# Moving a block's eight indirect DMAs behind the next low-part split on GpSimd

## The chip, the cores and the metric

The kernel runs on one core of one Trainium2 chip. The metric is the device time of one execution in microseconds (us), with everything from the first load to the last store in it. The kernel before takes 1283.18 us, the median of three runs (1283.1, 1283.18 and 1287.53).

The engines are named as the profile names them: PE is TensorE, DVE is VectorE, ACT is ScalarE, POOL is GpSimd, and SP is SyncE, which issues most of the DMAs. Each runs its own list of instructions in order; they meet only at semaphores.

## The reference

The program is a two-layer network on 4096 nodes of 128 features, in f32. Each layer is a graph part and a feed-forward part, each behind a layer norm and each added to the running x:

```python
x = x + L0_gnn(layernorm(x), adj)          # adj @ (basis-weighted x), + bias, relu
x = x + L0_ffn(layernorm(x))               # slice attention, state-space mixer on 64 slices
x = x + L1_gnn(layernorm(x), x2, adj, adj) # two branches, below
x = x + L1_ffn(layernorm(x))               # mixture of experts, below
```

The change lies in the third line. There the 4096x4096 matrix adj is multiplied with two 4096x128 matrices, the normed x and the weight x2. Each product goes through three 128x128 layers with relu, and a last layer merges the two:

```python
ax = a @ x;  h = ax + (1 + eps) * ax
for i in range(3): h = relu(h @ W[i].T + b[i])
out = concat(h1, h2) @ Wm.T + bm
```

The fourth line sends each node to the two experts (of eight) with the largest router weights:

```python
probs = softmax(xt @ Wr + br);  top_p, top_idx = top_k(probs, 2)
weights = top_p / top_p.sum()
h = gelu((xn * ln_g[e] + ln_b[e]) @ W1[e] + b1[e]);  y = h @ W2[e] + b2[e]
out = sum over the node's two experts of weights * y
```

## The kernel before

**Precision.** The large products run on operands of the type fp32r. The kernel splits each operand into a high part, rounded to that type, and a low part, the rest; one product becomes three matmuls: high by high, high by low, low by high (`mm3`, lines 258 to 260). The high part of adj is `ah`, a rounding copy on ACT (`split_act`, line 239). The low part is `al = raw - ah` (`split_rest`, line 247), on DVE for three units of four and on POOL for every fourth.

**Rounds and units.** adj is read twice, once for each layer. The second reading, pass 2, is in the kernel's middle. It goes in eight rounds (blocks of 512 nodes, `NB`), and each round in 16 units of 128x1024 elements, 512 KB each (`NU`). A unit is 12 matmuls on PE: two steps, each three for x2 and three for the normed x. Units lie in a ring of four buffers (`RING`): `raw`, `ah` and `al` of unit u share the slot u mod 4. The splits run three units ahead (`LEAD`): in slot u of a round, ACT, DVE and POOL work on unit u+3. ACT may write `ah` of a unit only when PE has used the unit four before it (`unit_used`). SP may load a `raw` only when the low part of the unit four before is done. POOL has units 3, 7, 11 and 15. It comes to unit 3 of a round in that round's slot 0, to unit 7 in slot 4, to unit 11 in slot 8 and to unit 15 in slot 12.

**Work between the units.** The work that follows a block's product is cut into pieces and put behind the units of the next round (`post2(slot, b)`, one piece after each unit). On PE, slots 1 to 3 hold the three layers (lines 668 and 669), slot 4 the merge (675, 676), slot 9 and 11 the transposes and the router product, and slot 14 the product that counts the rows of each expert (699 to 703). On DVE slot 8 writes the normed rows to `xs` (line 309), slots 12 and 13 choose the experts, and slot 15 works out each row's place in the slot table and writes it to `sli` (line 1487), which raises `slot_ok`.

**The indirect DMAs.** In slot 15 POOL waits for `slot_ok` and starts eight indirect DMAs, one for each of the two choices and four groups of 128 nodes (line 1712). Each writes 128 rows of 132 f32 from `xs` to the places in `sli` of the slot table `xg` in DRAM: the normed row, its position and its weight. They raise `xg_scat`. DVE waits for that before it writes `xs` again (slot 8 of the next round) and before it writes `sli` again (slot 15). After pass 2 come the last block's pieces without any units to lie between, then the experts, which read the slot table tile by tile.

**What sets the order.** There is no scheduler: each engine's order is the order of the calls, slot by slot, in `pass2` of that engine. On POOL, slot 15's eight DMAs stand ahead of slot 0 of the next round, and slot 0 holds the low part of that round's unit 3. Rounds are counted from 0. On POOL rounds 1 to 6 are a hardware loop (`Fori`); rounds 0 and 7 are written out.

Of the kernel before, what the change touches and what calls it, by code (L numbers as in the profile page):

```python
# [7 lines left out]
U32 = mybir.dt.uint32  # L8
# [9 lines left out]
NB = N // BW  # L18
NT = N // P
TB = BW // P  # L20
# [17 lines left out]
TOPK = 2  # L38
# [15 lines left out]
def build_network(nc, A, out_t, scratch_xn, scratch_w):  # L54
    xg = nc.dram_tensor("scratch_slots", (SPARE + SL, XW), F32).ap()
# [6 lines left out]
    with ctx:  # L62
        sems = {}

        def sem(name):
            if name not in sems:
                sems[name] = ctx.enter_context(nc.semaphore(name))
            return sems[name]
# [245 lines left out]
        def _(sp):  # L314
# [104 lines left out]

            sp.wait_ge(sem("unit_used"), 2 * NU * NB)  # L420
            sp.wait_ge(sem("wt_stored"), 16 * E)
            sp.wait_ge(sem("slot_ok"), NB + 1)
            sp.wait_ge(sem("xg_scat"), 16 * TOPK * TB * NB)
            for i in range(NTILE):
                load_rows(i)
# [17 lines left out]
        def _(pe):  # L443
# [131 lines left out]
            for hb in range(HB):  # L575
                last = nc.tensor.matmul(ps[0:1, 3, hb * P:(hb + 1) * P], hrr[:, hb:hb + 1], ident[:], start=True, stop=True)
            mixer_done(last)
            mixer_after(pe, "slices")
            for h in range(HEADS):
# [3 lines left out]
                last = nc.tensor.matmul(dst, bfx[0:1, h * HP:(h + 1) * HP], rrow[0:1, h * G:(h + 1) * G],  # L583
                                        start=False, stop=True)
            mixer_done(last)
            mixer_after(pe, "st")
            for m in range(6):
                w, c = (P, DI + m * P) if m < 4 else (64, 2 * DI + (m - 4) * 64)
# [3 lines left out]
            for kb in range(4):  # L592
                last = nc.tensor.matmul(ps[:, 3, 0:16], st_t[:, kb, :], hin[:, kb, NIN - 16:NIN], start=(kb == 0), stop=(kb == 3))
            mixer_done(last)

            for kb in range(4):
                last = nc.tensor.matmul(ps[0:64, 4, :], st_t[:, kb, 0:64], hin[:, kb, 0:DI], start=(kb == 0), stop=(kb == 3))
# [5 lines left out]
            for mb in range(4):  # L603
                last = nc.tensor.matmul(ps[0:64, 0, 0:HEADS], xtd[:, mb, 0:64], fcdt[:, mb, :], start=(mb == 0), stop=(mb == 3))
# [4 lines left out]
            for h in range(HEADS):  # L609
                last = nc.tensor.matmul(ps[0:64, 6, h * HP:(h + 1) * HP], mix[:, h, :], xdt[:, h, :], start=True, stop=True)  # L610
            mixer_done(last)
            mixer_after(pe, "gated")
            for b in range(4):
                last = nc.tensor.transpose(ps[:, 2, b * 64:(b + 1) * 64], yy[0:64, b * P:(b + 1) * P], ident[0:64, 0:64])
            mixer_done(last)
            mixer_after(pe, "ygt")
            for ob in range(4):
                for b in range(4):
                    last = nc.tensor.matmul(ps[:, 7, ob * 64:(ob + 1) * 64], hout[:, b, ob * P:(ob + 1) * P], ygt[:, b, :],
                                            start=(b == 0), stop=(b == 3))  # L620
            mixer_done(last)
            mixer_after(pe, "ott")
            for h in range(HEADS):
                o = HP * (h % 2)
                last = nc.tensor.matmul(ps[o:o + G, 3, (h // 2) * D:(h // 2 + 1) * D], ott[o:o + HP, h // 2, :],
                                        outwt[o:o + HP, h // 2, :], start=True, stop=True)
# [37 lines left out]
            def post2(slot, b):  # L664
                if 1 <= slot <= 3:
                    layer = slot - 1
                    pe.wait_ge(sem("g_ok"), 2 * (3 * b + layer) + 2)
                    nc.tensor.matmul(ps[:, 4, :], mlp[:, layer, :], g1[:], start=True, stop=True).then_inc(sem("mlp_ps"), 1)
                    nc.tensor.matmul(ps[:, 5, :], mlp[:, 3 + layer, :], g2[:], start=True, stop=True).then_inc(sem("mlp_ps"), 1)
                if slot == 4:  # L670
                    pe.wait_ge(sem("g_out"), 2 * b + 2)
                    pe.wait_ge(sem("b1_used"), b + 1)
                    if not isinstance(b, int) or b > 0:
                        pe.wait_ge(sem("slot_ok"), b)
                    nc.tensor.matmul(ps[:, 6, :], mlp[:, 6, :], g1[:], start=True, stop=False)
                    nc.tensor.matmul(ps[:, 6, :], mlp[:, 7, :], g2[:], start=False, stop=True).then_inc(sem("merge_ps"), 1)
                if slot == 5:
                    pe.wait_ge(sem("x3_ok"), b + 1)
                    for q in range(TB):
                        last = nc.tensor.transpose(ps[:, 7, q * P:(q + 1) * P], g2[:, q * P:(q + 1) * P], ident[:])  # L680
                    last.then_inc(sem("x3n_ps"), 1)
                if slot == 9:
                    pe.wait_ge(sem("ld_xn"), b + 1)
                    for q in range(TB):
                        last = nc.tensor.transpose(ps[:, 7, q * P:(q + 1) * P], xs[:, 0, q, 0:D], ident[:])
                    last.then_inc(sem("x3t_ps"), 1)
                if slot == 11:
                    pe.wait_ge(sem("x3t_ok"), b + 1)

                    pe.wait_ge(sem("b1_used"), min(b + 2, NB) if isinstance(b, int) else b + 2)  # L690
                    for q in range(TB):
                        last = nc.tensor.matmul(ps[:, 6, q * E:(q + 1) * E], g2[:, q * P:(q + 1) * P], wr[:], start=True, stop=True)
                    last.then_inc(sem("router_ps"), 1)
                if slot == 14:
                    pe.wait_ge(sem("consts_ok"), 2)
                    pe.wait_ge(sem("sel_ok"), b + 1)
                    if not isinstance(b, int) or b > 0:
                        pe.wait_ge(sem("macc_ok"), b)
                    nc.tensor.matmul(pos(0), upper[:], sel[:], start=True, stop=False, skip_group_check=True)
                    for q in range(TB - 1):  # L700
                        nc.tensor.matmul(pos(q + 1), ones[:], sel[:, q:q + 1, :].to_broadcast([P, TB - 1 - q, E]),
                                         start=False, stop=False, skip_group_check=True)
                    nc.tensor.matmul(pos(0), ones[:], macc[:].unsqueeze(1).to_broadcast([P, TB, E]), start=False, stop=True,
                                     skip_group_check=True).then_inc(sem("pos_ps"), 1)
# [37 lines left out]
            for slot in range(NU):  # L742
                post2(slot, NB - 1)
            pe.wait_ge(sem("macc_ok"), NB)
            pe.wait_ge(sem("slot_ok"), NB)
            nc.tensor.matmul(ps[:, 6, 192:192 + E], ones[:], macc[:], start=True, stop=True).then_inc(sem("pos_ps"), 1)

            def turn_in(i):
# [35 lines left out]
                    last = nc.tensor.transpose(ps[:, 7, r * P:(r + 1) * P], yt[:, i % 2, r * P:(r + 1) * P], ident[:])  # L784
                last.then_inc(sem("yo_ps"), 1)

            pe.wait_ge(sem("slot_ok"), NB + 1)
            turn_in(0)
            turn_in(1)
            for k in range(3):  # L790
# [12 lines left out]
            for b in range(NB):  # L803
# [3 lines left out]
                for q in range(TB):  # L807
                    last = nc.tensor.transpose(ps[:, b % 2, q * P:(q + 1) * P], zb[:, b % 2, q, :], ident[:])
# [810 lines left out]
        def _(pool):  # L1619
# [65 lines left out]
            nc.gpsimd.iota(ebase[:], [[N, E]], base=0, channel_multiplier=0, allow_small_or_imprecise_dtypes=True)  # L1685
            nc.gpsimd.iota(steps[:], [[SL, E]], base=0, channel_multiplier=0, allow_small_or_imprecise_dtypes=True)
            nc.gpsimd.iota(tnum[:], [[1, NTILE]], base=0, channel_multiplier=0, allow_small_or_imprecise_dtypes=True)
            nc.gpsimd.memset(macc[:], 0.0)
            nc.gpsimd.memset(xs[:], 0.0)
            nc.gpsimd.memset(ones[:], 1.0).then_inc(sem("consts_ok"), 1)  # L1690
            pool.wait_ge(sem("consts_ok"), 1)
            nc.gpsimd.affine_select(upper[:], ones[:], [[1, P]], ALU.is_ge, 0.0, base=-1, channel_multiplier=-1)\
# [2 lines left out]
            def post2(slot, b):  # L1695
                if slot == 6:
                    pool.wait_ge(sem("x3_ok"), b + 1)
                    nc.gpsimd.tensor_copy(res[:, bass.ts(b, BW)], g2[:]).then_inc(sem("res3_ok"), 1)
                if slot == 9:
                    pool.wait_ge(sem("consts_ok"), 2)  # L1700
                    pool.wait_ge(sem("ld_xn"), b + 1)
                    nc.gpsimd.tensor_copy(xs[:, 1, :, 0:D], xs[:, 0, :, 0:D])
                    for c in range(TOPK):
                        last = nc.gpsimd.tensor_copy(xs[:, c, :, D].bitcast(I32), idc[:, bass.ts(b, TB), c])
                    last.then_inc(sem("xs_own"), 1)
                if slot == 15:
                    pool.wait_ge(sem("consts_ok"), 2)
                    pool.wait_ge(sem("xs_own"), b + 1)
                    pool.wait_ge(sem("slot_ok"), b + 1)
                    for c in range(TOPK):  # L1710
                        for q in range(TB):
                            nc.gpsimd.indirect_dma_start(  # L1712
                                out=xg, out_offset=bass.IndirectOffsetOnAxis(ap=sli[:, c, q:q + 1].bitcast(U32), axis=0),
                                in_=xs[:, c, q, :], in_offset=None).then_inc(sem("xg_scat"), 16)

            def pass2(blk, ib, first, last):
                for u in range(NU):
                    nxt = after(blk, u, LEAD)
                    if u + LEAD < NU or not last:
                        split_rest(pool, nc.gpsimd, *nxt)  # L1720
                    if not first:
                        post2(u, ib - 1)

            pass2(NB, 0, True, False)
            with pool.Fori(1, NB - 1) as ib:
                pass2(ib + NB, ib, False, False)
            pass2(2 * NB - 1, NB - 1, False, True)

            for slot in range(NU):
                post2(slot, NB - 1)  # L1730

            def scatter(i):
                pool.wait_ge(sem("yo_ok"), i + 1)
# [65 lines left out]
```

## Time and profile before

| what | value |
|---|---|
| median of three runs | 1283.18 us |
| the profiled execution's own time | 1286.5 us |
| its span, first to last instruction | 1284.7 us |
| mean granted PE clock, share of full speed | 0.907 |
| PE busy | 1092.7 us (85%) |
| DVE, ACT, POOL busy | 803.2 (63%), 618.3 (48%), 556.8 us (43%) |
| indirect DMAs into the slot table (line 1712) | 64, 66.7 us busy on POOL |

A busy time is the sum of an engine's instructions. It tells how full an engine is, and not whether the end waits for it. Idle time before a group of instructions, with its releaser, tells who was waited for. The mean clock is that of the whole span; the clock of a stretch is asked for apart. Pass 2 runs from some 600 us to 1047 us of the span, and the pieces of the last block and the experts follow. All times in us below count from the span's start.

### The profile page before, as it was taken

To read this page: it belongs to the slowest core of one execution; us is meant where nothing else is said; L and a number is where in the kernel's file an instruction comes from. 1 tells how busy PE (TensorE), PEld (TensorE's weight loads), DVE (VectorE), ACT (ScalarE), POOL (GpSimd) and SP (SyncE) were. 2 spreads that over 40 slices of the span, in tenths; PEclk is the share of its full clock that TensorE was granted. 3 is DMA by queue.
4 is the path that set the end of the run, shared out by engine and by line. 5 is a ranking of instruction groups with operands and counts; after the bars stand their busy time and mean duration, and the time that the engine had idled before them with its cause. 6 is when DMAs were issued, how large, how long until landed. Compare 5 with 4: busy or idle time off the path is not lost.

```text
span 1284.7 us, 17039 instructions
## 1 busy us (share of the span) xinstructions
PE 1092.7 (85%) x4803; PEld 842.1 (66%) x4803; DVE 803.2 (63%) x1874; ACT 618.3 (48%) x1134; POOL 556.8 (43%) x467
## 2 busy tenths in 40 slices
PE   5999878888898968498999999999999981899982
PEld 4777656666676746255877667686868651787861
DVE  4999867776778752646436555363736433777764
ACT  3788655555555531126344434433434320677760
POOL 1877736744666441032223343334243332255561
PEclk9999888898989986678999999899999995899995
DMA  7920276666666651013655555545455411677745
GB/s 253 424 116 0 94 256 223 197 209 197 209 214 211 197 170 54 0 66 120 208 192 197 171 185 171 197 159 185 164 196 201 149 59 36 222 245 241 247 157 205
DMA packets 65950, 224.78 MB, mean 175 GB/s; under 512 B 12177, under 2 KB 13873, under 8 KB 59634
## 3 DMA queue, kind: packets, MB, share of 16 engines
q1 hardware_dynamic: 60338, 211.82, 48.5%
q0 software_dynamic: 4992, 10.36, 2.3%
q10 hardware_dynamic: 576, 2.10, 0.4%
q8 instruction: 17, 0.28, 0.1%
q14 instruction: 27, 0.22, 0.1%
HBM read 185.80 MB, written 38.45 MB: 175 GB/s over the span
## 4 chain that ended last, share of the span: by engine, by line
PE 43%; DVE 19%; issue 15%; POOL 14%; DMA 4%; ACT 3%; SPq 0%; DVEq 0%; POOLq 0%; ACTq 0%
PE ps L258 11%; PE ps L260 10%; PE ps L259 10%; POOL scratch_slots L1712 4%; POOL t_al L247 3%; DVE t_al L247 3%; POOL scratch_y L1736 3%; POOL t_lg L1645 2%; DVE t_acc L1159 2%; ACT t_ah L239 2%; PE ps L636 2%; DMA t_raw<-in_adjt 2%; PE ps L546 1%; DVE t_rt L1432 1%; POOL t_lg L1650 1%
## 5 line engine op out<-in xcount | busy, mean ns | idle before, releaser
L247 DVE TENSOR_TENSOR t_al<-t_raw,t_ah 128x1024 fp32r<-128x1024 f32 x192 | 261.6, 1370 | 204.2 <-ACT t_ah L239 203.9
L239 ACT ACTIVATE t_ah<-t_raw 128x1024 fp32r<-128x1024 f32 x256 | 267.8, 1055 | 244.8 <-PE ps L260 207.8
L247 POOL TENSOR_TENSOR t_al<-t_raw,t_ah 128x1024 fp32r<-128x1024 f32 x64 | 164.1, 2564 | 310.5 <-ACT t_ah L239 310.3
L258 PE MATMUL ps<-t_ah,t_x2h 128*128 128x512 f32 x256 | 115.4, 451 | 21.3 <-POOL t_al L247 18.1
L258 PE MATMUL ps<-t_ah,t_x0h 128*128 128x512 f32 x256 | 124.3, 486 | 9.9 <-DVE t_al L247 5.5
L1736 POOL DMA_INDIRECT scratch_y<-t_yo,t_idx x92 | 88.9, 966 | 82.4 <-ACT t_yo L1047 60.8
L259 PE MATMUL ps<-t_al,t_x0h 128*128 128x512 f32 x256 | 107.6, 420 | 0.0
L1712 POOL DMA_INDIRECT scratch_slots<-t_xs,t_sli x64 | 66.7, 1042 | 94.3 <-DVE t_sli L1487 77.3
L260 PE MATMUL ps<-t_ah,t_x0l 128*128 128x512 f32 x256 | 107.5, 420 | 0.0
L260 PE MATMUL ps<-t_ah,t_x2l 128*128 128x512 f32 x256 | 102.4, 400 | 0.0
L258 PE MATMUL ps<-t_ah,t_xnh 128*128 128x512 f32 x256 | 102.2, 399 | 0.0
L259 PE MATMUL ps<-t_al,t_x2h 128*128 128x512 f32 x256 | 102.0, 399 | 0.0
L260 PE MATMUL ps<-t_ah,t_xnl 128*128 128x512 f32 x256 | 101.7, 397 | 0.0
L259 PE MATMUL ps<-t_al,t_xnh 128*128 128x512 f32 x256 | 101.5, 397 | 0.0
L258 PEld LDWEIGHTS ps<-t_ah,t_x2h 128*128 128x128 f32 x256 | 49.4, 193 | 39.6 <-POOL t_al L247 23.1
L857 ACT ACTIVATE t_prod<-ps,t_node 128x128 f32<-128x128 f32 x256 | 69.7, 386 | 10.9 <-PE ps L260 8.6
L1030 ACT ACTIVATE t_gel<-ps,t_wbuf 128x512 f32<-128x512 f32 x92 | 63.3, 688 | 23.3 <-PE ps L260 22.9
L258 PEld LDWEIGHTS ps<-t_ah,t_x0h 128*128 128x128 f32 x256 | 52.9, 207 | 27.7 <-issue 17.2
L1645 POOL TENSOR_TENSOR t_lg<-t_lg,t_smx 128x512 f32<-128x512 f32 x32 | 52.8, 1659 | 40.7 <-DVE t_smx L1209 40.7
L258 PE MATMUL ps<-t_w2h,t_hth 128*128 128x512 f32 (+1 forms) x160 | 61.1, 382 | 8.4 <-DVE t_acc L1159 6.2
L1580 DVE TENSOR_TENSOR t_gelo<-t_gel,t_geh 128x512 fp32r<-128x512 f32 x92 | 63.7, 693 | 3.2
L259 PEld LDWEIGHTS ps<-t_al,t_x0h 128*128 128x128 f32 x256 | 53.1, 207 | 15.3 <-issue 6.7
(329 smaller groups left out, 2359.8 us busy)
## 6 DMA issues: line engine op xcount, KB each, us to landing
t_raw<-in_adjt SPq DMA_DIRECT2D x256, 512.0 KB, 3.9
t_wbuf<-scratch_weights SPq DMA_DIRECT2D x23, 1028.0 KB, 5.2
scratch_slots<-t_zi SPq DMA_DIRECT2D x16, 1056.0 KB, 25.4
scratch_weights<-t_wst SPq DMA_DIRECT2D x8, 1028.0 KB, 5.8
t_xr<-scratch_slots SPq DMA_DIRECT2D x23, 264.0 KB, 4.8
t_hin<-in_hin SPq DMA_DIRECT2D x1, 2336.0 KB
t_res<-in_xt SPq DMA_DIRECT2D x1, 2048.0 KB, 18.1
t_m1raw<-in_m SPq DMA_DIRECT2D x8, 256.0 KB, 5.9
```

The source lines that it names most:

```text
L239: nc.scalar.activation(ah[:, s, :], raw[:, s, :], ACT.Copy).then_inc(sem("rounded"), 1)
L247: which.tensor_tensor(al[:, s, :], raw[:, s, :], ah[:, s, :].bitcast(F32), ALU.subtract).then_inc(lo_sem(u), 1)
L258: nc.tensor.matmul(o, wh, mh, start=start, stop=False)
L259: nc.tensor.matmul(o, wh, ml, start=False, stop=False)
L260: return nc.tensor.matmul(o, wl, mh, start=False, stop=stop)
L636: last = nc.tensor.matmul(ps[:, par, :], msl[:, hb * D:(hb + 1) * D], sw_t[:, hb, bass.ts(b, BW)], start=(hb == 0), stop=(hb == HB - 1))
L857: last = nc.scalar.activation(prod[:, q % 2, i, :], ps[:, 5 + i // 4, (i % 4) * D:(i % 4 + 1) * D], ACT.Copy, scale=node[:, par, q, k:k + 1])
L1030: nc.scalar.activation(gel[:, k % 4, :], ps[:, k % 4, :], ACT.Gelu, bias=wbuf[:, i % NX, c:c + 1])\
L1580: nc.vector.tensor_tensor(gelo[:, k % 4, :], gel[:, k % 4, :], geh[:, k % 4, :].bitcast(F32), ALU.subtract)\
L1645: nc.gpsimd.tensor_tensor(hg(lg[:, q, :]), hg(lg[:, q, :]), smx[:, q, :].unsqueeze(2).to_broadcast([P, HEADS, G]), ALU.subtract).then_inc( ...
L1712: nc.gpsimd.indirect_dma_start(out=xg, out_offset=bass.IndirectOffsetOnAxis(ap=sli[:, c, q:q + 1].bitcast(U32), axis=0), in_=xs[:, c, q, : ...
L1736: nc.gpsimd.indirect_dma_start(out=ybuf, out_offset=bass.IndirectOffsetOnAxis(ap=idx[:, i, r:r + 1].bitcast(U32), axis=0), in_=yo[:, i % 2 ...
```

## The change

The eight DMAs of a block leave slot 15. They now stand in slots 1, 2 and 3 of the round that follows (three, three and two of them), so they come behind the low part of that round's unit 3 and ahead of the low part of unit 7. `scatter_rows` takes as its count the block's number plus two. `slot_ok` and `xs_own` each start with one more increment (from POOL's own memsets), so that the counts on which the loop waits begin above zero, and every wait on `slot_ok` is one higher. Since round 1 has no rows to put out, it is now written out, and the hardware loop holds rounds 2 to 6. Block 6's DMAs come right after round 7, ahead of the last block's pieces, and block 7's after them, as before.

```diff
-            sp.wait_ge(sem("slot_ok"), NB + 1)
+            sp.wait_ge(sem("slot_ok"), NB + 2)
...
-                        pe.wait_ge(sem("slot_ok"), b)
+                        pe.wait_ge(sem("slot_ok"), b + 1)
...
-            nc.gpsimd.memset(macc[:], 0.0)
-            nc.gpsimd.memset(xs[:], 0.0)
+            nc.gpsimd.memset(macc[:], 0.0).then_inc(sem("slot_ok"), 1)
+            nc.gpsimd.memset(xs[:], 0.0).then_inc(sem("xs_own"), 1)
...
-                if slot == 15:
+
+            def scatter_rows(b_and_2, first, count):
+                if first == 0:
                     pool.wait_ge(sem("consts_ok"), 2)
-                    pool.wait_ge(sem("xs_own"), b + 1)
-                    pool.wait_ge(sem("slot_ok"), b + 1)
-                    for c in range(TOPK):
-                        for q in range(TB):
-                            nc.gpsimd.indirect_dma_start(
...
+                    pool.wait_ge(sem("xs_own"), b_and_2)
+                    pool.wait_ge(sem("slot_ok"), b_and_2)
+                for k in range(first, first + count):
+                    c, q = divmod(k, TB)
+                    nc.gpsimd.indirect_dma_start(
...
-            def pass2(blk, ib, first, last):
+            def pass2(blk, ib, first, last, has_rows=True):
                 for u in range(NU):
                     nxt = after(blk, u, LEAD)
                     if u + LEAD < NU or not last:
                         split_rest(pool, nc.gpsimd, *nxt)
                     if not first:
                         post2(u, ib - 1)
+                    if 1 <= u <= 3 and has_rows:
+                        scatter_rows(ib, 3 * (u - 1), 3 if u < 3 else 2)
 
-            pass2(NB, 0, True, False)
-            with pool.Fori(1, NB - 1) as ib:
+            pass2(NB, 0, True, False, False)
+            pass2(NB + 1, 1, False, False, False)
+            with pool.Fori(2, NB - 1) as ib:
                 pass2(ib + NB, ib, False, False)
             pass2(2 * NB - 1, NB - 1, False, True)
 
+            scatter_rows(NB, 0, TOPK * TB)
             for slot in range(NU):
                 post2(slot, NB - 1)
+            scatter_rows(NB + 1, 0, TOPK * TB)
```

PE, DVE, ACT and SP have the same instructions in the same order as before; only POOL's list changes. In the rows below `L247` is a low part `al` on POOL, and `L1712` (before) and `L1714` (after) are the indirect DMAs. Before the change POOL's list around the head of the hardware loop is this: the four low parts of round 0, the loop's branch, and the loop body with units 3 and 7, one straight behind the other:

```order
L247 TENSOR_TENSOR t_al<-t_raw,t_ah 128x1024 x4
L1725 UNCONDITIONAL_BRANCH
L1725 ISA
L247 TENSOR_TENSOR t_al<-t_raw,t_ah 128x1024
L246 REGISTER_ALU
L247 TENSOR_TENSOR t_al<-t_raw,t_ah 128x1024
```

After the change the same place, the head of the loop, has the eight DMAs between unit 3 and unit 7:

```order
L247 TENSOR_TENSOR t_al<-t_raw,t_ah 128x1024
L1730 UNCONDITIONAL_BRANCH
L1730 ISA
L247 TENSOR_TENSOR t_al<-t_raw,t_ah 128x1024
L1714 DMA scratch_slots<-t_xs,t_sli 33280x132 x8
L246 REGISTER_ALU
L247 TENSOR_TENSOR t_al<-t_raw,t_ah 128x1024
```

The eight DMAs stand between the low parts of units 3 and 7 there. At the loop's end, and on into round 7, POOL's list differs so (minus is before, plus is after):

```order
-L1712 DMA scratch_slots<-t_xs,t_sli 33280x132 x8
-L1725 REGISTER_ALU
-L1725 COMPARE_AND_BRANCH
-L247 TENSOR_TENSOR t_al<-t_raw,t_ah 128x1024 x2
+L1730 REGISTER_ALU
+L1730 COMPARE_AND_BRANCH
+L247 TENSOR_TENSOR t_al<-t_raw,t_ah 128x1024
+L1714 DMA scratch_slots<-t_xs,t_sli 33280x132 x8
+L247 TENSOR_TENSOR t_al<-t_raw,t_ah 128x1024
 L1698 COPY t_res<-t_g 128x512
```

The eight DMAs of the loop's end are gone, and in round 7 too they stand between the low parts of unit 3 and unit 7.

## Rows read from the trace of the kernel before

**Rows 1.** The page, its busy times, chain of waits and costliest groups:

```profile
PE 1092.7 (85%) x4803; PEld 842.1 (66%) x4803; DVE 803.2 (63%) x1874; ACT 618.3 (48%) x1134; POOL 556.8 (43%) x467
...
L258 PE MATMUL ps<-t_ah,t_x2h 128*128 128x512 f32 x256 | 115.4, 451 | 21.3 <-POOL t_al L247 18.1
```

**Rows 2.** Who PE waited for in pass 2, 600 to 1043.5 us:

```profile
PE ps L258 <- POOL t_al L247: 18.1, 6, 3.1
```

**Rows 3.** Timeline of POOL around the start of round 4 (start, us, instruction, [idle before]):

```profile
812.59 1.01 POOL L1712 DMA_INDIRECT scratch_slots<-t_xs,t_sli  x1 [10.05 <-DVE t_sli L1487]
...
815.17 1.82 POOL L1712 DMA_INDIRECT scratch_slots<-t_xs,t_sli  x1 [0.30 <-issue]
...
823.33 2.36 POOL L247 TENSOR_TENSOR t_al<-t_raw,t_ah 128x1024 fp32r<-128x1024 f32 x1
835.08 2.37 POOL L247 TENSOR_TENSOR t_al<-t_raw,t_ah 128x1024 fp32r<-128x1024 f32 x1 [9.39 <-ACT t_ah L239]
```

**Rows 4.** Timeline of PE at the start of round 4, layer products and first matmuls of units:

```profile
817.22 1.02 PE L669 MATMUL ps<-t_g,t_mlp 128*128 128x512 f32 x2
...
820.85 1.02 PE L668 MATMUL ps<-t_g,t_mlp 128*128 128x512 f32 x2
821.71 1.02 PE L669 MATMUL ps<-t_g,t_mlp 128*128 128x512 f32 x2
825.74 0.80 PE L258 MATMUL ps<-t_ah,t_x2h 128*128 128x512 f32 x1 [3.01 <-POOL t_al L247]
...
831.03 1.44 PE L668 MATMUL ps<-t_g,t_mlp 128*128 128x512 f32 x2
832.30 1.02 PE L669 MATMUL ps<-t_g,t_mlp 128*128 128x512 f32 x2
...
843.59 0.39 PE L258 MATMUL ps<-t_ah,t_x2h 128*128 128x512 f32 x1
```

**Rows 5.** Timelines of ACT and DVE, start of round 4 and its slot 8:

```profile
811.12 1.06 ACT L239 ACTIVATE t_ah<-t_raw 128x1024 fp32r<-128x1024 f32 x1 [1.94 <-PE ps L260]
...
811.61 0.17 DVE L1487 CAST t_sli<-t_slr 128x8 int32<-128x8 f32 x1
...
814.93 1.23 DVE L247 TENSOR_TENSOR t_al<-t_raw,t_ah 128x1024 fp32r<-128x1024 f32 x1 [3.15 <-ACT t_ah L239]
...
824.43 2.35 DVE L247 TENSOR_TENSOR t_al<-t_raw,t_ah 128x1024 fp32r<-128x1024 f32 x1 [3.26 <-ACT t_ah L239]
...
850.22 1.36 DVE L309 TENSOR_SCALAR t_xs<-ps,t_mv,t_r 128x128 f32<-128x128 f32 x4
```

**Rows 6.** Timeline of PE at the start of round 2, the first with a wait:

```profile
706.38 1.02 PE L669 MATMUL ps<-t_g,t_mlp 128*128 128x512 f32 x2
...
713.29 1.02 PE L668 MATMUL ps<-t_g,t_mlp 128*128 128x512 f32 x2
```

**Rows 7.** Timeline of POOL, low part of unit 15 in rounds 1, 2 and 7:

```profile
684.82 2.40 POOL L247 TENSOR_TENSOR t_al<-t_raw,t_ah 128x1024 fp32r<-128x1024 f32 x1 [6.42 <-ACT t_ah L239]
...
741.77 2.40 POOL L247 TENSOR_TENSOR t_al<-t_raw,t_ah 128x1024 fp32r<-128x1024 f32 x1 [6.41 <-ACT t_ah L239]
...
1035.59 2.40 POOL L247 TENSOR_TENSOR t_al<-t_raw,t_ah 128x1024 fp32r<-128x1024 f32 x1 [6.59 <-ACT t_ah L239]
```

**Rows 8.** Stretches of PE alone: length, busy (instructions), granted clock, DMA share, GB/s:

```profile
640.00:706.00 66.00, 66.00 (x289) 1.00 0.58 197
706.00:710.50 4.50, 1.49 (x5) 1.00 0.14 45
767.40:772.00 4.60, 4.60 (x13) 0.67 0.64 224
825.80:833.00 7.20, 7.20 (x17) 0.58 0.75 278
```

**Rows 9.** Time to landing of the indirect DMAs of line 1712 (64 of them):

```profile
DMA to landing us min/median/max: 2.3/2.3/5.7
```

More of the change, by code:

```diff
@@ L744, in _ @@
             pe.wait_ge(sem("macc_ok"), NB)
-            pe.wait_ge(sem("slot_ok"), NB)
+            pe.wait_ge(sem("slot_ok"), NB + 1)
             nc.tensor.matmul(ps[:, 6, 192:192 + E], ones[:], macc[:], start=True, stop=True).then_inc(sem("pos_ps"), 1)
@@ L785, in turn_back @@
                 last.then_inc(sem("yo_ps"), 1)
-            pe.wait_ge(sem("slot_ok"), NB + 1)
+            pe.wait_ge(sem("slot_ok"), NB + 2)
             turn_in(0)
@@ L1705, in post2 @@
                     last.then_inc(sem("xs_own"), 1)
-                if slot == 15:
+            def scatter_rows(b_and_2, first, count):
+                if first == 0:
                     pool.wait_ge(sem("consts_ok"), 2)
-                    pool.wait_ge(sem("xs_own"), b + 1)
-                    pool.wait_ge(sem("slot_ok"), b + 1)
-                    for c in range(TOPK):
-                        for q in range(TB):
-                            nc.gpsimd.indirect_dma_start(
-                                out=xg, out_offset=bass.IndirectOffsetOnAxis(ap=sli[:, c, q:q + 1].bitcast(U32), axis=0),
-                                in_=xs[:, c, q, :], in_offset=None).then_inc(sem("xg_scat"), 16)
-            def pass2(blk, ib, first, last):
+                    pool.wait_ge(sem("xs_own"), b_and_2)
[3 more added lines that the diff above has]
+                    nc.gpsimd.indirect_dma_start(
+                        out=xg, out_offset=bass.IndirectOffsetOnAxis(ap=sli[:, c, q:q + 1].bitcast(U32), axis=0),
+                        in_=xs[:, c, q, :], in_offset=None).then_inc(sem("xg_scat"), 16)
+            def pass2(blk, ib, first, last, has_rows=True):
                 for u in range(NU):
```

## The prediction, as it was made before the changed kernel ran

> **What bounds the kernel now.** I read first the busy times, to see which engine is full. PE is busy 85% of the span, no other engine over 66% [rows 1]. A full PE is shortened only by less work or fewer waits, so I asked next who PE waits for. The costliest groups name one releaser for PE's first matmul of a unit: the low part on POOL, 18.1 us [rows 1]. Over pass 2 alone PE's list of waits has that one line: 18.1 us in six waits, the longest 3.1 [rows 2]. So pass 2 is PE work in one piece, but for six gaps, and all six are POOL's.
>
> The timeline of POOL says why. At the start of round 4 POOL begins the eight indirect DMAs at 812.59 us and has done them at 823.33; only then does it compute the low part of unit 3 (823.33 to 825.69), and PE goes on at 825.74 [rows 3, 4]. The input of that low part had been there long before: ACT rounded unit 3 from 811.12 to 812.18 [rows 5]. POOL had 10.7 us of other work queued ahead of it. The six waits are at the starts of rounds 2 to 7. Round 1 has no DMAs ahead of it, and its stretch is the control: from 640 to 706 us PE is busy 66.00 of 66.00 us, at a clock of 1.00 [rows 8].
>
> A wait costs twice. Behind it PE runs for a while at the lower level of its clock: 0.67 of full speed on average in the 4.6 us behind round 3's wait, 0.58 in the 7.2 us behind round 4's, where full speed is 2.4 GHz and 0.5 would be 1.2 GHz all through [rows 8]. Behind round 2's wait it did not fall.
>
> **The change, part by part.** It removes no instruction and adds none that matters on an engine that PE waits for (the two more increments sit on memsets in front of the loop, and one more round of POOL is written out instead of looped). It swaps two things on POOL: the eight DMAs and the low part of unit 3.
>
> *What the swap frees.* The step from the layer product of slot 2 (line 669) to that of slot 3 (line 668) spans unit 3. Without a wait the same step, one slot earlier, takes 820.85 - 817.22 = 3.63 us. With the wait it takes 713.29 - 706.38 = 6.91 us in round 2, so 3.28 us is the pure wait [rows 4, 6]. In round 4 it takes 831.03 - 821.71 = 9.32 us, and the product behind it 832.30 - 831.03 = 1.27 us instead of 821.71 - 820.85 = 0.86 us: 5.69 + 0.41 = 6.10 us in all, about 3.3 of them the wait, as in round 2, and the rest the low clock [rows 4].
>
> *The sum.* POOL's low part of unit 15 marks each round. Round 2 lasts 741.77 - 684.82 = 56.95 us and holds one pure wait of 3.28, so a round without a wait lasts 53.67 us [rows 6, 7]. Rounds 2 to 7 last 1035.59 - 684.82 = 350.77 us now and would last 6 x 53.67 = 322.0 us [rows 7]. The difference is 28.7 us. The ends: if only the waits go and as much low clock turns up elsewhere, 6 x 3.28 = 19.7 us; if in the timed runs each round lost what round 4 lost, 6 x 6.10 = 36.6 us.
>
> *Is unit 3 then in time?* POOL can start its low part at 812.2, when ACT is done, and ends at 814.6 (2.4 us, as in rows 7). PE wants it at about 822.2, half a microsecond behind the start of the product at 821.71 [rows 4, 5]. That is 7.6 us early.
>
> *What the moved DMAs cost.* They need `sli`, which DVE ends at 811.78 [rows 5], so they start behind the low part, at some 814.9, and by their own 10.7 us [rows 3] they end at 825.6. Queued behind them is the low part of unit 7. In round 4 it started at 835.08, released by ACT [rows 3]; take away the 6.10 us of round 4 and that is 829.0. So POOL is free 3.4 us before it could begin. PE reaches unit 7 at 843.59 [rows 4], or 837.5 without the 6.10. The low part must begin at 835.1, and the DMAs have from 814.9 to 835.1 = 20.2 us for what takes 10.7: they are hidden by the PE work of units 3 to 6, and each could take 2.5 us instead of 1.3 before PE feels it. I take 0 us. From the one slow DMA of the timeline, 1.82 us plus 0.30 between two [rows 3], all eight would take 17.0 us and end at 831.9: still 0. Below zero there is nothing, as PE waits for nothing else in the pass [rows 2].
>
> The third DMA of the eight took 1.82 us, when DVE computed a low part from 814.93 to 816.16; and DVE's low part at 824.43 took 2.35 us against 1.23, when POOL computed its own [rows 3, 5]. The Trainium skill, SBUF — State Buffer, section "SBUF: two separate sides", says that GpSimd cannot write an indirect DMA's descriptors while DVE holds the port that they share, and that the later of two such operations stands still until the other ends; the section "Who interferes with whom" has an operation with two SBUF inputs hold up only GpSimd's reads. By the first rule, taken at its hardest, three low parts of DVE in slots 1 to 3 would add 3 x 1.23 = 3.7 us to POOL, which then is free at 829.3, 0.3 us after unit 7 could begin and 5.8 before it must; by the second nothing is added. The time is the same by both, so neither is a rival.
>
> *Who waits for the DMAs.* DVE writes `xs` again in slot 8 and waits for their landing there. That write is at 850.22 in round 4, 844.1 without the 6.10 [rows 5]; the last DMA lands 2.3 us after 825.6, 5.7 at worst [rows 9], thus by 831.3, 12.8 us before. The second wait, in slot 15, comes later still. SP's queue is moved too: the load of unit 7's `raw` waits for unit 3's low part, so it is issued at 814.6 instead of 825.7, and those behind it in step. It can only be early. The DMA engines then carry the load and the DMAs in the same stretch. In the busiest one, 825.8 to 833.0, their share is 0.75 [rows 8], and the load has till 829 to land, 14 us.
>
> *The tail.* Block 6's DMAs stand behind round 7 with no low part after them, before and after the change, so pieces and experts from 1044 us on keep their time. I count 0 for them.
>
> **The time.** The profiled execution took 1286.5 us (span 1284.7, 1.8 around it); less 28.7 it is 1257.8. It lay 3.3 us above the median of 1283.18. If the 3.3 lie in the tail or anywhere outside the six rounds, the median falls by all of 28.7, to 1254.5; if they are low clock in the six rounds, the gain is 25.4 and the median again 1257.8. I take 1255.
>
> **The rivals.**
> 1. *The wait goes, the clock does not come back.* For: the low clock behind the waits varied (none at round 2, 2.6 us at round 4), so what sets it is not seen whole. Against: PE runs 66 us without a gap at 1.00. Gain 19.7 us, 1263.5 us.
> 2. *Nothing is won.* The DMAs and the loads collide, and ACT waits for `raw` of units 7 and 8 as long as PE now waits for POOL. For: the share of 0.75 where the backlog is loaded. Against: 14 us of room. 1283 us.
> 3. *Slower: the wait moves from unit 3 to unit 7.* Its place is slot 4, its price 6 us for each us by which the DMAs pass 20.2 us, and it makes the kernel slower than before when they pass 20.2 + 28.7/6 = 25.0 us, 3.1 us each. At 3.5 us each it is 7.8 us a round, less 4.8: +18 us, 1301 us. For: one DMA in eight is at twice the others when other work runs beside it. Against: none in the eight of rows 3 is over 1.82 us.
> 4. *It doesn't do what it says.* The lists show the low part of unit 3 ahead of the DMAs in rounds 2 to 7, so this is left with almost nothing.
>
> **How the numbers follow.** Forecast (both parts come back, 22 to 36 us) 0.83; rival 1: 0.10; rival 2: 0.04; rival 3: 0.02; rival 4: 0.01. The range of 8 in 10 goes from 1248, near the upper end of the gain, to 1264, where rival 1 ends. About 0.5% (6.4 us) is what a measurement can tell from no change: faster by more has the forecast, rival 1 and little else, 0.94; same 0.04; slower 0.02.
>
> **What would show it.** In the profile after, PE's waits in pass 2 are empty of POOL's low part, and PE's busy share is 1.00 from 600 to some 1015 us with a granted clock of 1.00; low parts of unit 15 stand 53.7 us apart; POOL starts the DMAs 0.3 us behind unit 3's low part and idles about 3 us before unit 7's, released by ACT. I am wrong if a wait for unit 7's low part stands in PE's list, if ACT waits for `raw` at the round's start, or if the clock in the rounds stays below 1.00 although PE never idles.

## The result, and the profile after

The changed kernel takes 1254.95 us, the median of four runs (1254.27 to 1257.23), against 1283.56 us before in the same session (1283.1 to 1287.53). The ratio is 0.9775, with a 95% interval of 0.9758 to 0.9793: 28.6 us less. The forecast was 1255, with 1248 to 1264 as its range.

The profiled execution of the changed kernel has a span of 1252.9 us at a mean granted clock of 0.921 (before: 1284.7 us at 0.907). Its page shows the same work, and less idle time of PE before the first matmul of a unit:

```profile
PE 1076.7 (86%) x4803; PEld 830.7 (66%) x4803; DVE 799.9 (64%) x1874; ACT 616.8 (49%) x1134; POOL 554.3 (44%) x467
...
L258 PE MATMUL ps<-t_ah,t_x2h 128*128 128x512 f32 x256 | 115.2, 450 | 3.2 <-issue 3.2
```

Against [rows 1] the 18.1 us of POOL are gone; the 3.2 us that are left were there before (21.3 - 18.1). PE's list of waits between 600 and 1013 us has no line at all, where [rows 2] had its one. The stretches of PE say the same (length, busy, granted clock, DMA share, GB/s):

```profile
600.00:690.00 90.00, 90.00 (x404) 1.00 0.61 211
690.00:1000.00 310.00, 310.00 (x1367) 1.00 0.56 195
```

PE is busy 400 of 400 us at full clock; [rows 8] had that in its first row alone. Next the timeline of POOL at the start of round 4, the answer to [rows 3]:

```profile
801.59 2.39 POOL L247 TENSOR_TENSOR t_al<-t_raw,t_ah 128x1024 fp32r<-128x1024 f32 x1 [9.72 <-ACT t_ah L239]
804.14 1.01 POOL L1714 DMA_INDIRECT scratch_slots<-t_xs,t_sli  x1 [0.16 <-issue]
...
813.02 0.96 POOL L1714 DMA_INDIRECT scratch_slots<-t_xs,t_sli  x1 [0.30 <-issue]
818.30 2.37 POOL L247 TENSOR_TENSOR t_al<-t_raw,t_ah 128x1024 fp32r<-128x1024 f32 x1 [4.32 <-ACT t_ah L239]
```

Unit 3 comes first and is released by ACT. The eight DMAs follow and end at 813.98, and POOL then idles 4.3 us until ACT releases unit 7. On PE, the answer to [rows 4], the step over unit 3 is 814.66 - 811.03 = 3.63 us, that of a unit without a wait, and unit 7 begins at 826.85:

```profile
811.03 1.02 PE L669 MATMUL ps<-t_g,t_mlp 128*128 128x512 f32 x2
...
814.66 1.02 PE L668 MATMUL ps<-t_g,t_mlp 128*128 128x512 f32 x2
...
826.85 0.39 PE L258 MATMUL ps<-t_ah,t_x2h 128*128 128x512 f32 x1
```

POOL's low parts of unit 15 in rounds 1, 2 and 7, the answer to [rows 7]:

```profile
682.07 2.40 POOL L247 TENSOR_TENSOR t_al<-t_raw,t_ah 128x1024 fp32r<-128x1024 f32 x1 [6.48 <-ACT t_ah L239]
...
735.77 2.40 POOL L247 TENSOR_TENSOR t_al<-t_raw,t_ah 128x1024 fp32r<-128x1024 f32 x1 [6.47 <-ACT t_ah L239]
...
1004.33 2.40 POOL L247 TENSOR_TENSOR t_al<-t_raw,t_ah 128x1024 fp32r<-128x1024 f32 x1 [6.59 <-ACT t_ah L239]
```

Round 2 lasts 53.70 us (53.67 were forecast), and rounds 2 to 7 last 322.26 us against 350.77: 28.5 us less. The tail behind them is 248.57 us against 249.11. The two spans differ by 31.8 us, and the 2.75 us left over lie ahead of round 2, where the change does nothing that counts. That part differs from execution to execution: in the ten traces of this case the low part of unit 15 in round 1 starts anywhere from 677.62 to 685.96 us, at 682.07 and 680.54 in two of the changed kernel alone.

### The profile page after: what moved, and what is told of

The parts are those of the page before. It is cut to its first block, busy times and chain, and to the rows that moved or that the text cites. A ratio compares the mean times of both kernels' runs of the same rounds, so it can differ in the third digit from the quotient of the medians.

```text
span 1252.9 us, 17030 instructions
## 1 busy us (share of the span) xinstructions
PE 1076.7 (86%) x4803; PEld 830.7 (66%) x4803; DVE 799.9 (64%) x1874; ACT 616.8 (49%) x1134; POOL 554.3 (44%) x467
## 4 chain that ended last, share of the span: by engine, by line
PE 54%; DVE 16%; issue 12%; POOL 10%; DMA 4%; ACT 3%; SPq 0%; DVEq 0%; POOLq 0%; ACTq 0%
PE ps L258 13%; PE ps L260 13%; PE ps L259 13%; POOL scratch_y L1743 3%; DVE t_al L247 3%; POOL t_al L247 2%; DVE t_acc L1159 2%; POOL t_lg L1645 2%; PE ps L668 2%; PE ps L546 2%; PE ps L669 2%; PE ps L636 2%; DMA t_raw<-in_adjt 2%; ACT t_ah L239 1%; DVE t_acc L1156 1%
## 5 line engine op out<-in xcount | busy, mean ns | idle before, releaser
L247 DVE TENSOR_TENSOR t_al<-t_raw,t_ah 128x1024 fp32r<-128x1024 f32 x192 | 258.8, 1355 | 198.7 <-ACT t_ah L239 198.5
L247 POOL TENSOR_TENSOR t_al<-t_raw,t_ah 128x1024 fp32r<-128x1024 f32 x64 | 164.7, 2574 | 343.0 <-ACT t_ah L239 343.0
L1714 POOL DMA_INDIRECT scratch_slots<-t_xs,t_sli x64 | 63.6, 993 | 34.4 <-issue 18.0
L1030 ACT ACTIVATE t_gel<-ps,t_wbuf 128x512 f32<-128x512 f32 x92 | 63.2, 688 | 22.9 <-PE ps L260 22.6
L258 PEld LDWEIGHTS ps<-t_ah,t_x0h 128*128 128x128 f32 x256 | 51.7, 202 | 28.5 <-issue 17.4
L260 PE MATMUL ps<-t_w2h,t_htl 128*128 128x512 f32 (+1 forms) x160 | 60.6, 380 | 0.0
```

The source lines that it names most:

```text
L247: which.tensor_tensor(al[:, s, :], raw[:, s, :], ah[:, s, :].bitcast(F32), ALU.subtract).then_inc(lo_sem(u), 1)
L258: nc.tensor.matmul(o, wh, mh, start=start, stop=False)
L260: return nc.tensor.matmul(o, wl, mh, start=False, stop=stop)
L1030: nc.scalar.activation(gel[:, k % 4, :], ps[:, k % 4, :], ACT.Gelu, bias=wbuf[:, i % NX, c:c + 1])\
L1714: nc.gpsimd.indirect_dma_start(out=xg, out_offset=bass.IndirectOffsetOnAxis(ap=sli[:, c, q:q + 1].bitcast(U32), axis=0), in_=xs[:, c, q, : ...
```

## The experiments

The theory is that a wait at unit 3 costs what POOL has queued ahead of its low part, less some 7 us of slack, and that six such waits, with the low clock behind them, are the whole gain. The rivals are that each DMA in the old place costs its share, that the DMAs themselves or their traffic cost the time, and that the moved DMAs are only just hidden. In all variants block 6's and block 7's DMAs stay where they were, and the hardware loop holds rounds 2 to 6 as in the changed kernel, so that nothing that follows comes from the loop itself.

**The control.** The changed kernel again, beside the next three.

> The changed kernel as it is, as the control for the kernels run beside it. Every theory: 1255 us, ratio to before 0.978, PE never idle in rounds 1 to 7 of pass 2.

Measured: 1254.51 us, ratio 0.9767 (0.9739 to 0.9795).

**Four, six and seven DMAs ahead of unit 3.** The kernel before, with `AHEAD` of the eight in slot 15 (`count` is `AHEAD` there, and all eight in round 7 and after it) and the rest in slots 2 and 3 of the next round:

```diff
                     pool.wait_ge(sem("slot_ok"), b + 1)
...
+                    rows(0, count)
...
+                    if 1 <= u <= 3 and has_rows:
+                        rows(max(AHEAD, 3 * (u - 1)), min(ALL_ROWS, 3 * u))
```

> Four of a block's eight indirect DMAs stand ahead of the low part of unit 3 (in slot 15), four behind it (slots 1 and 2). Theory (POOL's own time ahead of unit 3 is the cost, and only what passes the slack of about 7.2 us): POOL is free again at the place that was 817.0 us in round 4, 2.8 us before the low part must begin, so no wait: 1255 us, equal to the changed kernel. Rival (each DMA ahead of unit 3 costs its share): half of the gain is lost, about 1269 us.

In the code the four behind stand in slots 2 and 3, not 1 and 2; in POOL's list that is the same place, straight behind the low part of unit 3.

Measured: 1255.7 us, ratio 0.977 (0.9747 to 0.9793), the control's time. Half of the DMAs in the old place cost nothing; the rival that gives each its share is out.

> Six of the eight DMAs ahead of the low part of unit 3, two behind. Theory: POOL is free at the place that was 820.8 us in round 4, 1.0 us too late: six waits of 1.0 us, 1261 us, and if a wait this short already lowers the clock, up to 1269 us. Rival (each DMA costs its share): 1276 us.

Measured: 1261.63 us, ratio 0.9817 (0.9793 to 0.984).

> Seven of the eight DMAs ahead of the low part of unit 3, one behind. Theory: POOL is free at 822.05, 2.3 us too late: 13.5 us of waits in six rounds, 1268.5 us if the clock stays up, 1277 us if it falls as behind the waits of 3.3 us. Rival (each DMA costs its share): 1280 us.

Measured: 1269.85 us, ratio 0.9876 (0.9851 to 0.9901). With six ahead, the list of what PE waited for in pass 2 (us in total, times, longest), and behind it the stretch of PE from 690 to 1000 us:

```profile
PE ps L258 <- POOL t_al L247: 4.2, 6, 0.7
```

The stretch (length, busy, granted clock, DMA share, GB/s):

```profile
690.00:1000.00 310.00, 305.80 (x1335) 1.00 0.56 193
```

The same two views with seven ahead, waits first:

```profile
PE ps L258 <- POOL t_al L247: 10.5, 6, 1.8
```

The stretch:

```profile
690.00:1000.00 310.00, 299.47 (x1307) 1.00 0.56 190
```

Six waits each, of 0.7 and of 1.8 us. The clock is 1.00 in both: behind waits this short it did not fall.

**Fills in place of the DMAs.** All eight DMAs behind unit 3, and memsets of scratch tiles where they had been:

```diff
                     pool.wait_ge(sem("slot_ok"), b + 1)
...
+                    rows(0, count)
+                    if count == AHEAD:
+                        for t in (wbuf[:, 0, :], wbuf[:, 1, :], wbuf[:, 2, :], pad[:], xr[:], yt[:], yo[:],):
+                            nc.gpsimd.memset(t, 0.0)
...
+            AHEAD, ALL_ROWS = 0, TOPK * TB
```

> The DMAs stand behind the low part of unit 3, as in the changed kernel, and in their old place POOL fills seven scratch tiles with zeros (memsets of 11848 elements a partition in all, about 10.5 us, no transfer), in rounds 1 to 6. Theory (the cost is POOL's time ahead of unit 3, whatever fills it): the six waits of 3 us are back, about 1283 us. Rival (the cost is in the DMAs, their descriptors and their traffic beside the loads): 1255 us.

Measured: 1269.98 us, ratio 0.9887 (0.9863 to 0.991). The number was missed by 13 us. The timeline of POOL at the start of round 4 and PE's list of waits tell why. The timeline:

```profile
804.91 5.33 POOL L1713 MEMSET t_wbuf<- 128x2056 f32 x3 [9.39 <-DVE t_sli L1487]
...
815.11 2.35 POOL L247 TENSOR_TENSOR t_al<-t_raw,t_ah 128x1024 fp32r<-128x1024 f32 x1
```

PE's list of waits:

```profile
PE ps L258 <- POOL t_al L247: 11.0, 6, 2.0
```

The fills took 815.11 - 804.91 = 10.2 us where the DMAs took 10.7, and they started 0.7 us sooner behind `sli` (idle 9.39 us instead of 10.05, [rows 3]). So POOL is free 1.2 us earlier, the listed wait is 1.8 us (2.0 in one round) instead of 3.0, and behind waits of that length the clock did not fall. The mechanism stands: work with no transfer costs here what seven DMAs cost (waits of 11.0 and 10.5 us in all, 1269.98 and 1269.85 us). Counted from `sli`, POOL is free after 9.39 + 10.2 = 19.6 us with the fills and after 10.05 + 9.5 = 19.5 us with seven DMAs.

**More ahead of unit 3.** The kernel before, with two fills behind its eight DMAs in rounds 1 to 6 (`count` is 9 elsewhere):

```diff
                     pool.wait_ge(sem("slot_ok"), b + 1)
...
+                    rows(0, TOPK * TB)
+                    if count != 9:
+                        for t in (wbuf[:, 0, :], wbuf[:, 1, :],):
+                            nc.gpsimd.memset(t, 0.0)
```

> The kernel before, with two fills of 2056 elements a partition (3.7 us) behind the eight DMAs and ahead of the low part of unit 3. Theory: each of the six waits grows by 3.7 us, to 7.0 us: 1283 + 22 = 1305 us, and more low clock behind each wait than the 1.5 us of before, up to 1316 us. Rival (PE's wait is not set by POOL's free time): under 1290 us.

Measured: 1308.79 us, ratio 1.0182 (1.0155 to 1.021). From 690 to 1000 us PE's clock is 0.94. PE's list of waits:

```profile
PE ps L258 <- POOL t_al L247: 39.1, 6, 6.6
```

**Work behind the moved DMAs.** The changed kernel with fills between the last DMA and the low part of unit 7, first a short one (`wbuf`, `pad`, `xr`), then a long one (all seven tiles, and two of them again):

```diff
                     if 1 <= u <= 3 and has_rows:
                         scatter_rows(ib, 3 * (u - 1), 3 if u < 3 else 2)
+                    if u == 3 and has_rows:
+                        for t in (wbuf[:, 0, :], wbuf[:, 1, :], wbuf[:, 2, :], pad[:], xr[:],):
+                            last_pad = nc.gpsimd.memset(t, 0.0)
```

> The changed kernel with fills of 9800 elements a partition (about 8.7 us) behind the eight DMAs and ahead of the low part of unit 7. Theory: DMAs and fills take some 18.8 us of the 20.2 us between the low part of unit 3 and the latest start of that of unit 7: nothing is lost, 1255 us. Rival (the moved DMAs are just hidden and any more shows): 6 x 8.7 - 6 x 3 = 34 us more, 1289 us.

Measured: 1258.35 us, ratio 0.9791 (0.9765 to 0.9816). The end of POOL's fills in round 4:

```profile
822.48 1.43 POOL L1729 MEMSET t_xr<- 128x1584 f32 x1
823.87 2.41 POOL L247 TENSOR_TENSOR t_al<-t_raw,t_ah 128x1024 fp32r<-128x1024 f32 x1
```

No wait of PE for a low part, and the six rounds last 1006.43 - 682.82 = 323.6 us (its POOL timeline, unit 15), 1.35 us more than the changed kernel's. The interval just covers the control's ratio of 0.9767. So 8.4 us more on POOL, from 815.47 to 823.87, cost close to nothing: the moved DMAs are not just hidden. The 1.35 us have another place. POOL's low part of unit 7 now runs beside two low parts of DVE, which take 5.56 us from the first's start to the second's end (4.28 in the changed kernel). So DVE ends `xs` later, at 837.51 us in round 4, and PE's transposes of slot 9 (line 685) begin right behind it, at 837.57; in the changed kernel `xs` was ready 1.1 us before they began. PE's list has one such wait, of 0.3 us.

> As the one before, with fills of 15960 elements a partition (about 14.2 us) behind the DMAs. Theory: 24.3 us where 20.2 to 20.6 are free, so six waits for the low part of unit 7 of about 3.5 us: 1255 + 21 = 1276 us, and 1284 us if the clock falls behind them as it did before. Rival (more room than was worked out): 1255 us.

Measured: 1290.5 us, ratio 1.0063 (1.0035 to 1.0092), 6 us over the upper number. The trace is that of the fastest of the five executions, 1285.14 us, whose part ahead of round 2 is the shortest of all traces. PE's list of waits:

```profile
PE ps L258 <- POOL t_al L247: 22.6, 6, 6.1
```

The timeline of PE, first matmul of unit 7 in rounds 2 and 4:

```profile
721.24 0.80 PE L258 MATMUL ps<-t_ah,t_x2h 128*128 128x512 f32 x1 [6.08 <-POOL t_al L247]
...
839.15 0.80 PE L258 MATMUL ps<-t_ah,t_x2h 128*128 128x512 f32 x1 [3.29 <-POOL t_al L247]
```

The wait has moved to unit 7, as the third rival had it. Five of the six are listed at 3.3 us, near the 3.5 expected; the one in round 2 is 6.1 (POOL's timeline has two slow DMAs there, of 1.89 and 1.66 us, and a low part of unit 7 of 3.29 us), and the low clock (0.96 from 690 to 1000 us) is the rest.

**All of it in one table.** The rounds are measured from the low part of unit 15 in round 1 to that in round 7, on POOL's timeline of each kernel; "more" is against the changed kernel's 322.26 us. Each row is from one profiled execution.

| kernel | listed waits, us | rounds 2 to 7, us | more | more less waits | clock, 690 to 1000 |
|---|---|---|---|---|---|
| changed; four ahead | none | 322.26; 322.26 | 0 | 0 | 1.00 |
| six ahead | 6 x 0.7 = 4.2 | 327.96 | 5.7 | 1.5 | 1.00 |
| seven ahead | 10.5 | 334.32 | 12.1 | 1.6 | 1.00 |
| fills ahead | 11.0 | 334.85 | 12.6 | 1.6 | 1.00 |
| before | 18.1 | 350.77 | 28.5 | 10.4 | 0.97 |
| long fill behind | 22.6 | 358.26 | 36.0 | 13.4 | 0.96 |
| eight and fill | 39.1 | 374.55 | 52.3 | 13.2 | 0.94 |

Listed waits fall 0.25 us short of the true ones (a matmul's modelled end lies behind the start of the next), which is the 1.5 us in rows where the clock stayed up. In the kernel before, 10.4 - 1.5 = 8.9 us are left for the low clock. The gain of 28.5 us is thus 19.6 us of waits and 8.9 us of clock.

## Why the prediction was right

*What bounds the kernel.* Right. PE's six waits for POOL were all that kept pass 2 from being solid PE work, and they are gone.

*The sum.* 28.7 us forecast, 28.5 in the rounds and 28.6 in the medians. What made it exact was to take a round without its wait from the trace itself, rather than a sum of durations: the low clock came in by itself. That the median hit 1255 within 0.1 us is in part luck. The forecast left open whether the 3.3 us by which the profiled execution lay above the median belonged to the six rounds. The traces put 2.75 us of the difference between their spans ahead of round 2, which speaks for the lower of its two values, 1254.5; but the kernel before has one trace here, and the timed executions of the changed kernel alone lie up to 3 us apart.

*The ends.* The lower end, waits alone at 6 x 3.28 = 19.7 us, is what the table has for the waits (19.6).

*Unit 3 in time.* Right. POOL ended it at 803.98 in round 4, and PE went on with it half a microsecond behind its product at 811.03: 7.5 us early, 7.6 were forecast. With six ahead the forecast wait was 1.0 us, and a round became 0.95 us longer (5.7 / 6).

*The moved DMAs.* Hidden, as forecast; both fills behind them bracket the room. 8.4 us more were all but free, and 13.9 (822.85 to 836.76, the long fill in round 4) were not. The 20.2 us of room were right: the low part of unit 7 must begin near 826.85 - 2.4 = 824.4, which is 20.3 us behind the first DMA at 804.14. The long fill measures the room directly: there the low part begins 836.76 - 812.98 = 23.8 us behind the first DMA, and the wait is 3.3 listed, 3.5 in truth, which leaves 20.2. The DMAs used 9.8 us of it, not 10.7, as none of the eight was slow in round 4.

*The slow DMA.* The forecast put the 1.82 us of the third DMA [rows 3] beside DVE's low part, which ran at the same time [rows 5], gave two rules for it and took neither as a cost. The first of them, at its hardest 3.7 us more on POOL in each round, is the one that the traces bear out in kind: a DMA that begins while DVE computes a low part is held up until that low part ends. Before the change DVE's ends at 816.16 and the DMA at 816.99, 0.83 us later. In the ten traces of this case the timelines show 623 of these DMAs one by one. 62 took over 1.2 us; each of the 62 began 0.15 us or more behind the start of a low part of DVE, while that still ran, and ended 0.8 to 1.0 us behind its end. None of the others took over 1.17 us. In round 4 of the changed kernel no DMA falls so. Two of DVE's low parts there:

```profile
804.27 1.23 DVE L247 TENSOR_TENSOR t_al<-t_raw,t_ah 128x1024 fp32r<-128x1024 f32 x1 [3.15 <-ACT t_ah L239]
...
813.76 1.22 DVE L247 TENSOR_TENSOR t_al<-t_raw,t_ah 128x1024 fp32r<-128x1024 f32 x1 [3.26 <-ACT t_ah L239]
```

Beside the first of these two POOL starts its second DMA:

```profile
805.45 0.96 POOL L1714 DMA_INDIRECT scratch_slots<-t_xs,t_sli  x1 [0.30 <-issue]
```

It begins 0.05 us before DVE's low part ends. Another, at 809.24, begins 0.03 us before DVE's next low part starts. In round 2 of the same kernel two DMAs do begin well inside low parts of DVE (701.88 to 703.11 and 706.36 to 707.58) and are slow. The second, at 706.75, took 1.66 us; the first is this one:

```profile
702.03 1.89 POOL L1714 DMA_INDIRECT scratch_slots<-t_xs,t_sli  x1 [0.31 <-issue]
```

So the moved DMAs lost 1.6 us to this in round 2 and nothing in rounds 3 to 7. How the starts fall was not planned, and the room of 20.2 us covers it either way. In the kernel before, 0.86 us of the 3.28 us of round 4's wait were this delay (an estimate, 1.82 - 0.96), since it stood ahead of unit 3.

DVE's own low part that had taken 2.35 us beside POOL's [rows 5] took 1.22 once POOL's had moved away. The Trainium skill, SBUF — State Buffer, section "Who interferes with whom", has just this pair: two SBUF inputs on DVE against a GpSimd operation that reads SBUF, and not against one that only writes. The trace agrees for the low parts, and for the fills, which only write: one of 1024 elements took 0.96 us at 813.30 beside a low part of DVE and 0.96 at 814.19 without. The forecast read this rule as adding nothing to the indirect DMAs, and that does not come out: they are held up as an operation that reads SBUF would be. They take their places from `sli` in SBUF, which would fit, but no run here separates the reading from the rest of the DMA's work.

*Who waits for the DMAs.* Nobody. Their median time to landing rose from 2.3 us [rows 9] to 3.7 (at worst 6.1). They now run in a busier stretch: in round 4 the DMA engines' share is 0.93 from 804 to 814 us, where it was 0.67 from 812.5 to 823.3 before, and above the 0.75 that the forecast took as the busiest. That the loads are what slows the landing was not tested. DVE writes `xs` 19.5 us behind the last one (833.47 against 813.98).

*The rivals.* Low clock without waits: out, the clock is 1.00 throughout. Nothing won: out. The wait moved to unit 7: real, but only with 13.9 us of added work (the long fill), where it came at its forecast place and made the kernel slower than before. Its price had been put too low. The forecast counted the waits alone and had the kernel slower than before only from 25.0 us behind the first DMA; with 23.8 us in round 4 it already was, since 11.9 us of low clock came on top of the waits. No variant beat the changed kernel, and in the rounds none can by POOL's order alone, since by the profile PE never idles there.

## What to carry to other kernels

If the busiest engine waits for a short producer, look at what stands ahead of that producer on its own engine, and swap the two when the work ahead has a later deadline. Work out three times from the trace: when the input is there, when the consumer wants it, and how long the displaced work may take before the next deadline. Only what passes the slack costs (four of eight DMAs in the old place cost nothing, six cost some 6 us), so a share of the work or a share of the engine's time tells nothing of the gain.

## What the runs showed of the hardware

The price of a wait of PE has a step in these runs. Behind 18 waits listed at 0.7 to 2.0 us (six in each of three kernels) the clock stayed at full speed, the 2.4 GHz level. Behind waits listed at 3.0 us it fell for a while in five rounds of six, and 8.9 us were added to the 19.6 us of waits. Behind waits of 3.3 us (one of 6.1) and of 6.5 us, 11.9 and 11.7 us were added. There it fell behind all twelve. For each fall that is 1.8, 2.0 and 2.0 us, so longer waits cost little more clock than those of 3.0 us. The dear step was that from waits listed at 1.8 us (one at 2.0) to waits of 3.0: it made the six rounds 15.9 us longer, 7 of them waits and 8.9 low clock. Where between 2.0 and 3.0 the clock begins to fall was not tested.

An indirect DMA that POOL started while DVE computed a low part (two inputs in SBUF) took up to 1.95 us instead of 0.96: it ended 0.8 to 1.0 us behind DVE's low part in all 62 slow cases. A fill beside the same instruction was not slowed.
